# Last channel tile's high halves made earlier by ScalarE, and image 1's convolved result fetched in quarters

**Profile.** The page is one execution under the profiler, slowest core; times in us unless marked ns, Lnnn a source line. Parts: engine busy times, 40 slices in busy tenths (PEclk is TensorE's granted clock), DMA queues, the critical chain, the costliest instruction groups (busy, mean ns, idle before and its releaser), DMA issues.

```text
span 737.7 us, 19393 instructions; the slowest of 8 cores (726.3 to 737.7 us)
## 1 busy us (share of the span) xinstructions
PE 595.7 (81%) x7802; PEld 493.5 (67%) x7802; DVE 548.1 (74%) x1118; ACT 395.6 (54%) x880; POOL 242.3 (33%) x238
## 2 busy tenths in 40 slices
PE   0234771999999997999898684499998998899895
PEld 0234771999999964766443684499988996476542
DVE  5987854788999855997699764377888985574396
ACT  0778680334665657854677464033464666785400
POOL 3886150000343435422698202000033442542200
PEclk9996895999999999889989695599999999999988
DMA  8954998689996830790489999799999773000047
GB/s 255 329 214 193 241 248 221 185 234 244 248 228 154 199 106 0 259 331 26 128 247 299 303 286 247 218 280 255 245 269 232 166 177 103 2 1 1 1 199 257
DMA packets 142505, 144.40 MB, mean 196 GB/s; under 512 B 8656, under 2 KB 127952, under 8 KB 136656
## 3 DMA queue, kind: packets, MB, share of 16 engines
q1 hardware_dynamic: 107984, 126.12, 60.8%
q10 hardware_dynamic: 34432, 17.04, 8.7%
HBM read 82.32 MB, written 60.82 MB: 194 GB/s over the span
## 4 chain that ended last, share of the span: by engine, by line
PE 56%; DVE 23%; ACT 6%; issue 5%; DMA 4%; POOL 3%; SPq 1%; DVEq 0%; ACTq 0%; POOLq 0%
PE bank L1909 29%; PE bank L1929 16%; DVE N L1719 4%; PE bank L1829 3%; DVE N L1339 3%; DVE VB L1584 3%; DVE RAW L1712 3%; PE bank L1849 2%; PE bank L1918 2%; DVE TW L1584 2%; DVE ST L1377 2%; DMA X<-x 1%; DMA filters<-N 1%; ACT YS L978 1%; DMA XS<-convolved 1%
## 5 line engine op out<-in xcount | busy, mean ns | idle before, releaser
L1929 PE MATMUL bank<-N 128*128 128x384 f16 x768 | 143.3, 335 | 0.0
L1909 PE MATMUL bank<-X,TW 128*128 128x120 f16 (+1 forms) x2016 | 122.8, 223 | 23.6 <-DVE TW L1584 19.7
L1909 PEld LDWEIGHTS bank<-X,TW 128*128 128x128 f16 x2016 | 118.6, 100 | 24.7 <-issue 24.7
L1909 PE MATMUL bank<-X,VB 128*128 128x120 f16 (+1 forms) x2016 | 120.1, 220 | 3.4 <-issue 1.6
L1909 PEld LDWEIGHTS bank<-X,VB 128*128 128x128 f16 x2016 | 115.9, 99 | 4.2 <-issue 4.2
L1929 PEld LDWEIGHTS bank<-N 128*128 128x128 f16 x768 | 76.7, 100 | 45.5 <-issue 0.7
L1134 ACT ACTIVATE YS<-bank,VB 128x128 f32<-128x128 f32 x128 | 48.2, 456 | 84.2 <-PE bank L1909 81.7
L836 POOL TENSOR_SCALAR N<-X,NRM 128x512 f32<-128x512 f32 x32 | 31.9, 999 | 178.6 <-DVEq L1333 81.2
L1134 ACT ACTIVATE N<-bank,VB 128x128 f32<-128x128 f32 x128 | 48.2, 457 | 55.6 <-PE bank L1909 55.5
L978 ACT ACTIVATE N<-X,NRM 128x512 f16<-128x512 f32 (+1 forms) x80 | 62.9, 807 | 17.3 <-ACT YS L1134 8.8
L1584 DVE COPY TW<-RAW 32x1536 f16<-32x1536 f16 x88 | 52.4, 595 | 25.8 <-DMA RAW<-filters 18.4
(11 more groups left out here) (198 smaller groups left out, 1103.6 us busy)
## 6 DMA issues: line engine op xcount, KB each, us to landing
X<-x SPq DMA_DIRECT2D x16, 1024.0 KB, 16.4
X<-normalized SPq DMA_DIRECT2D x6, 2016.0 KB, 20.8
RAW<-filters SPq DMA_DIRECT2D x160, 64.0 KB, 4.6
normalized<-N SPq DMA_DIRECT2D x4, 2304.0 KB, 9.5
normalized<-N SPq DMA_DIRECT2D x8, 1152.0 KB, 16.3
convolved<-YS ACTq DMA_DIRECT2D x32, 256.0 KB, 4.9
convolved<-N ACTq DMA_DIRECT2D x32, 256.0 KB, 5.7
out<-RAW SPq DMA_DIRECT2D x16, 512.0 KB, 4.8
```

Source lines behind the costliest of these rows:

```text
L1909: mm = pe.matmul(o, lhs, rhs, start=(n == 0 and wl == 0 and xl == 0), stop=(n == len(blocks) - 1 and wl == 1))
L1929: mm = pe.matmul(o, pixels(1, t, nt, lo), wt[:, t, :], start=(fresh and t == tiles[0] and lo == 0 and wt is W1h), stop=(last and t == tile ...
```

**Starting point.**

| | before |
|---|---|
| median of 3 runs | 740.04 us (736.45 to 741.11) |
| profiled execution | 739.58 us |
| its span, slowest core | 737.7 us (cores: 726.3 to 737.7) |
| TensorE matmul busy | 595.7 us, 81% |
| VectorE busy | 548.1 us, 74% |
| ScalarE busy | 395.6 us, 54% |
| GpSimd busy | 242.3 us, 33% |
| mean granted TensorE clock, slowest core | 0.916 |
| chain that ended last | PE 56%, DVE 23%, ACT 6%, issue 5%, DMA 4%, POOL 3% |

**Computes.**

```python
# layer 0: x = x + conv(gn(x)); one 7x7 filter per image and channel
out = lax.conv_general_dilated(x_r, wgt, window_strides=(1, 1), padding=[(3, 3), (3, 3)], feature_group_count=b * c)
# layer 1: x = x + attention(gn(x))
A  = einsum('mc,bcn->bmn', WA, xf) + bA
Bm = softmax(einsum('mc,bcn->bmn', WB, xf) + bB, axis=1)
Vm = softmax(einsum('mc,bcn->bmn', WV, xf) + bV, axis=1)
gd = einsum('bmn,bkn->bmk', A, Bm)
Z  = einsum('bmk,bkn->bmn', gd, Vm)
out = einsum('cm,bmn->bcn', WR, Z) + bR
```

**Patch.** The constant `AHEAD` becomes the number of last-tile lows that VectorE makes before the block loop (6, it was 2 by a number in the code). ScalarE makes all eight highs of the last tile within the parked sums: four behind sum 7 and one each behind sums 8 to 11; before, three were made behind sums 9 to 11 and five inside the block loop. GpSimd makes all copies of the last tile ahead of the block loop; before, four of them stood inside it. In image 1, whose stored result is fetched by whole channels, each of the first three tiles is fetched in four pieces, one in each of four successive packs (positions 2 to 5 behind the tile's end), instead of two halves at positions 2 and 5.

```diff
-AHEAD = 3
+AHEAD = 6
+LAST_HIGHS = {7: range(0, 4), 8: (4,), 9: (5,), 10: (6,), 11: (7,)}
...
+Y_PIECES = {PPT + 2: (0, 2), PPT + 3: (2, 4), PPT + 4: (4, 6), PPT + 5: (6, 8)}
...
         def x1_whole(i, t):
-            return sum((2 + (t == CT - 1)) * (1 if BY_CHANNEL[n] else GC) * 16 for n in range(i + 1))
+            return sum(((len(Y_PIECES) if BY_CHANNEL[n] else 2) if t < CT - 1 else 3) * (1 if BY_CHANNEL[n] else GC) * 16
+                       for n in range(i + 1))
...
-                    if tile_at(k, Y_FIRST) is not None:
-                        fetch_y(tile_at(k, Y_FIRST), 0, Y_HALF)
-                    if tile_at(k, Y_SECOND) is not None:
-                        fetch_y(tile_at(k, Y_SECOND), Y_HALF, PPT)
+                    if BY_CHANNEL[i]:
+                        for at, (p0, p1) in Y_PIECES.items():
+                            if tile_at(k, at) is not None:
+                                fetch_y(tile_at(k, at), p0, p1)
+                    else:
+                        if tile_at(k, Y_FIRST) is not None:
+                            fetch_y(tile_at(k, Y_FIRST), 0, Y_HALF)
+                        if tile_at(k, Y_SECOND) is not None:
+                            fetch_y(tile_at(k, Y_SECOND), Y_HALF, PPT)
...
-                for m in range(SHARED, (CT - 1) * CHUNKS + NR):
+                for m in range(SHARED, OUTS):
                     normalize(i, m)
                 for nt in range(NT):
-                    if nt < CHUNKS - NR:
-                        normalize(i, (CT - 1) * CHUNKS + NR + nt)
...
-                    if j >= PARTIAL - AHEAD:
-                        high(i, LAST + j - (PARTIAL - AHEAD))
+                    for m in LAST_HIGHS.get(j, ()):
+                        high(i, LAST + m)
...
                 for nt in range(NT):
                     s = nt % NR
-                    if nt < CHUNKS - AHEAD:
-                        high(i, (CT - 1) * CHUNKS + AHEAD + nt)
...
-                for m in range(SHARED + 5, LAST + 2):
+                for m in range(SHARED + 5, LAST + AHEAD):
                     low(i, m)
...
-                    if nt < CHUNKS - 2:
-                        low(i, LAST + 2 + nt)
+                    if nt < CHUNKS - AHEAD:
+                        low(i, LAST + AHEAD + nt)
```

**Predicted.** TensorE was taken as the limit, waiting at the second layer's start for the last tile's split and softmax. Gains of 3.5 us from the highs (1.9 an image) and 0.5 from the quarters gave 736.0 us against 740.04, range 730.5 to 740.5.

**Outcome.** The edit hardly moved the run time (+0.35%).

The changed kernel took 741.85 us against 740.2 us before (medians of 22 runs each, more than the three that stand above); the ratio is 1.0035, with a 95% interval of 1.0019 to 1.0052. All ratios here leave out the runs in which one die ran longer at a lower clock. It is slower by about 2.6 us. The profiled execution has spans of 728.0 to 739.8 us over the cores, before 726.3 to 737.7.

The account below looks back on a forecast made before the run.

Parts of the forecast that it names:

- forecast of the highs: Start of the second layer: four early highs fill ScalarE's idle time, gaining 1.9 us an image, 3.5 us taken for two.
- 3.08 us of idleness: ScalarE before the sum read at 632.68: four highs of about 0.75 us fit, so the next sum is read on time.
- 0.65 us earlier: Start of the second layer: the first projection can be read when TensorE has finished it, about 0.65 us sooner.
- their excess of 1.25 us: Steps from the first attention block: 0.7 us over the settled pace to 643.73, then 0.55 us more to 650.83.
- The sum of 1.9 us an image: Highs' gain: 0.65 + 0.7 + 0.55 us, at most 3.8 us for two images, taken as 3.5.
- 3.5 us had been taken: Highs' gain for both images, set below the 3.8 us maximum because image 0 has a lower clock in this stretch.
- the scale of the last tile: Start of the second layer: said to be ready since about 628.2, with VectorE idle 6.84 us for the first high half.
- the one on the quarters: Image 1's fetches beside the filters: same bytes, DMA saturated at share 1.11, only the queue redistributed; 0.5 us counted.
- account of the places: Image 1's fetches: two quarters come before one filter fetch and one before the next.
- The way to the other side: Quarters at half rate hold filters some 3 us in each of three tiles, highs delay sums: 749 us; slower by over 1%, 0.05.
- The rival's second half: Within the 749 us case: the earlier highs delay the sums; slower by over 1% had chance 0.05.

**Why the prediction missed.**

The forecast was 736.0 us, 730.5 to 740.5; the changed kernel took 741.85 us, above that range, and slower by a factor of 1.0035 where a gain of half a per cent was forecast.

**What was forecast of the highs was nearly right.** ScalarE was said to have 3.08 us of idleness in which four highs fit; they took 2.92 us and 0.27 us was left. The first attention block was to start 0.65 us earlier; TensorE's wait for it shrank from 2.83 to 2.25 us, by 0.58. The steps behind it were to lose their excess of 1.25 us (0.7 and 0.55); from the first attention block to the seventh projection it was 9.50 us before and 8.40 us after, so they lost 1.10 us. The sum of 1.9 us an image was measured, on cores that ran the projection and attention stage at the full clock, as 1.9 us in image 0 (83.7 us with the old highs, 81.75 us with the early ones) and 1.7 us in image 1 (82.62 and 80.95 us). With the early highs and the halves kept the kernel was 3.4 us faster (ratio 0.9953), where 3.5 us had been taken. One reading was wrong without bearing on the sum: the scale of the last tile was said to be ready since about 628.2 us, but that is when VectorE fell idle; the reduction that completes the scale (L1332) starts at 625.88 us and takes 0.17 us.

**The step that failed is the one on the quarters**: that they "only redistribute the queue", for a gain of 0.5 us. It took bytes as all that matters of a fetch. With the quarters alone the kernel was 4.1 us slower (ratio 1.0056). This is the main cause of the measured outcome: a quarter of 32 partitions, read from memory with an outer count of 8, has 8 rows in flight where a half has 16. The filters that VectorE needs for its next Toeplitz matrices are issued behind it, and those issues became slow: on the mean of the eight cores the eight of them took 10.6 instead of 5.9 us, and TensorE then waited 5.9 instead of 1.7 us for the matrices. Over the eight cores image 1's convolution took 4.9 us longer. Quarters of the same bytes, at the same four places and with the same number of issues, but cut by pixels so that each has 64 partitions, brought the kernel, early highs included, to a ratio of 0.9937, no slower than halves (0.9953). What hides the highs' gain is therefore the shape and not the number or the place of the fetches, which can have cost 1 us of the convolution at most. The prediction's account of the places was also off by one, two quarters ahead of one fetch of filters and one ahead of the next: SyncE issues two ahead of each, the same 1 MB that a half had.

**The way to the other side was half right.** It said that a quarter on half as many partitions moves at half the rate and holds up the filters, some 3 us in each of three tiles. The mechanism was there, as a tail with a chance of 5%. The rate fell to about 0.7 rather than a half, since 32 rows took 4.2 us where 64 took 5.8 us, and the delay was 4 to 5 us in all and not some 9, because TensorE's wait grew at the first of the three tiles only. The number of partitions was not the right measure either: a piece of 80 had 10 rows in flight, one of 64 had 16. The rival's second half, that the early highs delay the sums, did not happen.

**The warning could be read in the profile before.** The last tile's two small pieces of 32 partitions were in that kernel too, and its trace shows 8 rows in flight for each of them, 4.1 and 3.8 us for 32 rows, beside 5.8 to 7.1 us for the 64 rows of a half. The stretch where the quarters were to go had a DMA share of 1.11, so there was no idle DMA engine to pay for it.

That the issues of the filters are slow because their own parts queue on the engines that the quarter holds is argued and not shown; the records don't name the engine of a packet. The Trainium skill, page "DMA: Bandwidth & Descriptors", section "Why a DMA increments its semaphore by 16 and not by 1", states that a DMA issued as these are takes the lowest-numbered engines; no run here shows which they were.

**What to carry to other kernels.**

When a DMA is cut into pieces, look at the outermost counts, not only at the bytes, and cut along the inner dimension: here pieces with an outer count of 16 in memory had 16 rows in flight, and those with 8, 12 and 20 had fewer. A saturated DMA share that falls while the consumer waits longer (here from 1.07 to 0.89) is a sign to count the rows in flight. And measure two changes apart: here one gained 3.4 us and the other lost 4.1 us, and together they looked like almost nothing.

**What the hardware showed that was not expected.**

- The most frequent number of rows in flight was the largest common divisor up to 16 of the outer counts: 16 for 64 partitions with an outer count of 16 in memory, 8 for 32 with 8, 12 for 48 with 12, and 10 for 80 with 20. The 80 partitions took 11.0 to 11.7 us, while 64 took 5.3 us in the same run.
- A row of 16 KB took longer when more were in flight: 1.23 us with 16 and 0.88 us with 8 in a first piece. Half the rows in flight gave about 0.7 of the rate.
- A slow transfer showed in the issues behind it and not in their flight: the eight filter fetches took SyncE 10.6 us instead of 5.9 us to issue, while the last of them landed 9.1 us after its issue, before 8.6 us.
- A stall of TensorE had an echo. On core 3 of the changed kernel TensorE waited 5.80 us for the filters, the granted clock fell to 1.2 GHz during that wait, and the next 180 matmuls took 12.03 us, where 180 took 10.13 us some 16 us later. In the kernel before the same core waited 2.30 us there and the clock stayed at 2.4 GHz.
